# The low part of the gate/up weight tiles made by VectorE instead of GpSimd, in a fused AdaLN feed-forward kernel

### What is the reference?

```python
# layer 0: x (8,128,512), F = 1376, one LoRA adapter (rank 16) for each of the 8 batch rows
gate = x @ W_gate.T + 0.5 * (x @ A_gate[i].T) @ B_gate[i].T
up   = x @ W_up.T   + 0.5 * (x @ A_up[i].T)   @ B_up[i].T
act  = silu(gate) * up
down = act @ W_down.T + 0.5 * (act @ A_down[i].T) @ B_down[i].T
x    = x + down @ kernel + bias + (adapter mixed for each row, and a shared one)(down)
# layer 1: a 512x512 weight picked for each row, then base weight + top-2 of 8 LoRA experts
y    = x @ weight[j].T
x    = x + y @ W_base.T + b_base + experts(y)
```

### What does the change do?

The function that makes a gate/up tile's low part moves from GpSimd's program to VectorE's, with the same wait and the same signal. On VectorE it stands at the head of each trip, before the product of that trip; the tile for the second half's first trip comes after the split of that half's x. Only the four quarter pieces of the very first tile stay on GpSimd.

```diff
 # GpSimd
-            def split_gu(t, s):
-                pool.wait_ge(gu_hi, t + 1)
-                sub(gu_tile(s, LO), raw_gu[:, s, :], gu_tile(s, HI)).then_inc(gu_lo, 1)
...
             for h in range(HALVES):
-                split_gu(FT * h + 1, 1)
                 if h == 0:
                     make_constants()
                     for t in range(FT):
-                        if 0 < t < FT - 1:
-                            split_gu(t + 1, (t + 1) % 2)
                         split_wd(t, t, t % 2)
                         split_const(t, t % 2)
                 else:
                     split_wd(FT * h, 0, 0)
-                    split_gu(FT * h + 2, 0)
                     split_wd(FT * h + 1, 1, 1)
                     with pool.Fori(1, PAIRS) as i:
                         for s in range(2):
-                            split_gu(i * 2 + (FT * h + s + 1), 1 - s)
                             split_wd(i * 2 + (FT * h + s), i * 2 + s, s)
...
                     split_a(h + 1)
-                    split_gu(FT * (h + 1), 0)
 # VectorE
+            def split_gu(t, s):
+                dve.wait_ge(gu_hi, t + 1)
+                sub(gu_tile(s, LO), raw_gu[:, s, :], gu_tile(s, HI)).then_inc(gu_lo, 1)
...
                 if h == 0:
+                    dve.wait_ge(gu_lo, 1)
+                    split_gu(1, 1)
                     dve.wait_ge(small_in, 16)
                 split_b(t0, 0)
...
+                if h:
+                    split_gu(t0 + 1, 1)
...
                 def first_step(t):
+                    if 0 < t < FT - 1:
+                        split_gu(t + 1, (t + 1) % 2)
...
                     for t in (t0, t0 + 1):
+                        if t > t0:
+                            split_gu(t + 1, 0)
                         product(t)
...
                             t = i * 2 + (t0 + s)
+                            split_gu(t + 1, 1 - s)
                             product(t)
...
                     split_x(h + 1)
+                    split_gu(FT * (h + 1), 0)
```

### What did one profiled run look like?

One profiled execution on the slowest core, in us unless ns is written; L12 is line 12 of the kernel. 1 busy time (PEld: TensorE's weight loads), 2 busy tenths in 40 slices (PEclk: granted clock), 3 DMA queues, 4 the chain that ended last, 5 costly groups with the idle time before them and its releaser, 6 DMA issues.

```text
span 335.4 us, 4864 instructions
## 1 busy us (share of the span) xinstructions
PE 321.4 (96%) x1608; PEld 265.7 (79%) x1608; DVE 143.0 (43%) x234; ACT 152.6 (45%) x293; POOL 152.8 (46%) x133
## 2 busy tenths in 40 slices
PE   7987999999999999989999997999999999989996
PEld 5865888888888888868888885888888888877984
DVE  0547364677434433363845403323222124154553
ACT  4546544555355337565355404444443324566320
POOL 3449654465265235854503408443434410885200
PEclk9997999999999999999999997999999999999999
DMA  6666866755985303648112892725243800460003
GB/s 188 172 212 225 284 196 229 244 167 185 152 258 185 161 0 127 202 168 283 42 73 63 201 242 73 229 69 185 78 132 110 285 25 3 141 235 3 0 2 125
DMA packets 28725, 49.91 MB, mean 149 GB/s; under 512 B 4032, under 2 KB 16320, under 8 KB 27424
## 3 DMA queue, kind: packets, MB, share of 16 engines
q1 hardware_dynamic: 27840, 46.76, 45.6%
q10 hardware_dynamic: 864, 2.88, 2.7%
HBM read 46.49 MB, written 3.15 MB: 148 GB/s over the span
## 4 chain that ended last, share of the span: by engine, by line
PE 80%; issue 6%; SPq 5%; DVE 4%; POOL 2%; DMA 1%; ACT 1%; POOLq 0%; DVEq 0%; ACTq 0%
PE ps_z L945 33%; PE ps_gate L945 18%; PE ps_up L945 18%; PE ps_td L945 5%; PE ps_x L945 5%; DVE da_hl L712 2%; POOL gu_hl L418 1%; SPq L253 1%; SPq L237 1%; DMA x_res<-in_consts 1%; DVE x_res L851 1%; DVE x_res L939 1%; ACT da_hl L475 1%; SPq L259 1%; SPq L282 1%
## 5 line engine op out<-in xcount | busy, mean ns | idle before, releaser
L418 POOL TENSOR_TENSOR gu_hl<-gu_raw,gu_hl 128x1024 fp32r<-128x1024 f32 (+1 forms) x25 | 54.9, 2198 | 58.4 <-ACT gu_hl L475 58.3
L945 PE MATMUL ps_z<-da_hl 128*128 128x512 f32 x264 | 65.8, 398 | 0.0
L945 PE MATMUL ps_gate<-x_hl,gu_hl 128*128 128x512 f32 x252 | 62.8, 399 | 2.3 <-POOL gu_hl L418 2.3
L945 PE MATMUL ps_up<-x_hl,gu_hl 128*128 128x512 f32 x252 | 61.4, 392 | 0.0
L734 DVE TENSOR_TENSOR silu_act<-ps_up,silu_act 128x512 f32<-128x512 f32 x21 | 14.5, 691 | 106.8 <-PE ps_up L945 85.9
L945 PEld LDWEIGHTS ps_z<-da_hl 128*128 128x128 f32 x264 | 50.6, 192 | 11.4
L945 PEld LDWEIGHTS ps_gate<-x_hl,gu_hl 128*128 128x128 f32 x252 | 48.0, 192 | 13.0 <-issue 2.9
L945 PEld LDWEIGHTS ps_up<-x_hl,gu_hl 128*128 128x128 f32 x252 | 45.9, 188 | 9.1
L517 ACT ACTIVATE silu_act<-ps_gate 128x512 f32<-128x512 f32 x21 | 12.5, 597 | 53.3 <-PE ps_gate L945 53.3
L418 POOL TENSOR_TENSOR ad_hl<-ad_raw,ad_hl 128x64 fp32r<-128x64 f32 x22 | 8.0, 362 | 53.9 <-ACT da_hl L475 53.9
L475 ACT ACTIVATE da_hl<-silu_act 128x512 fp32r<-128x512 f32 x22 | 13.9, 631 | 37.4 <-DVE silu_act L734 37.4
(11 more groups left out here) (175 smaller groups left out, 458.5 us busy)
## 6 DMA issues: line engine op xcount, KB each, us to landing
gu_raw<-in_w_gu SPq DMA_DIRECT2D x21, 512.0 KB, 4.3
ring<-in_l_w SPq DMA_DIRECT2D x8, 1024.0 KB, 4.9
b_raw<-in_b_gu SPq DMA_DIRECT2D x88, 64.0 KB, 3.1
wd_raw<-in_w_d SPq DMA_DIRECT2D x22, 256.0 KB, 2.8
x_res<-in_consts SPq DMA_DIRECT2D x11, 256.0 KB, 3.2
ring<-in_lora_ab SPq DMA_DIRECT2D x4, 512.0 KB, 7.2
stage<-in_b_d SPq DMA_DIRECT2D x32, 64.0 KB, 2.2
b_own<-beff_out SPq DMA_DIRECT2D x16, 128.0 KB, 5.2
```

Source lines behind the costliest of these rows:

```text
L418: return nc.gpsimd.tensor_tensor(out_, whole, f32(hi), ALU.subtract)
L945: return nc.tensor.matmul(out_, w, m, start=start, stop=stop, skip_group_check=True)
```

### How long did it take before?

| what | before |
|---|---|
| median of 3 runs (lowest to highest) | 336.12 us (334.99 to 336.19) |
| profiled execution, its own time / span | 337.25 us / 335.4 us |
| granted TensorE clock, mean | 0.989 |
| TensorE matmul (PE) busy | 321.4 us, 96% |
| VectorE (DVE) busy | 143.0 us, 43% |
| ScalarE (ACT) busy | 152.6 us, 45% |
| GpSimd (POOL) busy | 152.8 us, 46% |
| chain that ended last, by engine | PE 80%, issue 6%, SP queue 5%, DVE 4%, POOL 2% |

### What was expected?

TensorE, busy for 96% of the span, was taken to bound the kernel. Steady trips give nothing; at the second half's start +0.85 us load slip and -1.1 us low-part gain sum to about -0.2 us: 335.9 us, range 334.2 to 337.6.

### Did it help?

The kernel now needs 0.58% less time.

| | before | after |
|---|---|---|
| median of 20 runs (lowest to highest) | 335.9 us (333.92 to 338.38) | 334.14 us (331.44 to 336.79) |
| ratio after / before | | 0.9942, 95% interval 0.9916 to 0.9968 |
| profiled execution, its own time / span | 337.25 / 335.4 us | 334.55 / 332.7 us |
| VectorE / GpSimd busy | 143.0 / 152.8 us | 156.2 / 100.7 us |
| TensorE busy | 321.4 us | 319.1 us |

The change made the kernel 0.6% faster, about 1.9 us by the ratio. Single runs of either kernel lie over 4 us apart, so it takes many to see it.

What follows compares the result with a forecast made beforehand.

Steps and rivals of the forecast that it cites:

- Steady trips give nothing: Steady trips: TensorE waits for nothing and low parts are ready most of a trip early, so the move gains nothing there.
- VectorE has room for them: Steady trips: VectorE, 43% busy, has room ahead of its product for the moved subtractions.
- VectorE's price of 1.25 us for a low part: Each of the 21 moved subtractions would take an estimated 1.25 us on VectorE, against about 2.4 us on GpSimd.
- The start of the second half comes later: Second half's start: b split and b loads up to 1.25 us later; gate's adapter matmuls may wait some tenths, vanishing later.
- The late load slips by 0.85 us and eats most of the 1.1 us gained: Second half's late gate/up load: issue and landing slip 0.85 us; the faster low part gains 1.1 us before TensorE's start.
- The slowed matmuls after the wait stay: After TensorE's stall in the second half, twelve matmuls keep taking 4.60 us, unless the shorter wait spares them.
- The rival with VectorE paying GpSimd's 2.4 us (338.5 us): VectorE takes 2.4 us per moved tile, loads slip by that, stall gains nothing: 338.5 us; slower by over 0.5%: 0.15.

### Why was the prediction right in its place and wrong in its size?

The change moved the low part of the gate/up tiles from GpSimd to VectorE. It made the kernel 0.6% faster, 334.14 against 335.9 us, ratio 0.9942 (0.9916 to 0.9968). The prediction was 335.9 us, a gain of 0.2 us from about 336.1, with a range of 334.2 to 337.6; the measured time lies just under it.

The main cause: one gate/up tile, the fourth of the second half, stands in the SP queue behind 1 MB of stores and 1 MB of other loads. So it is issued late and lands some 9 us after its issue (8.8 us in the changed kernel, where the median of such loads is 4.4). TensorE then waits for that tile's high and low parts. The low part took 2.36 us on GpSimd and takes 1.23 us on VectorE, so TensorE's wait fell from 2.26 to 1.16 us; and after the shorter wait the granted clock stayed at 2.4 GHz, where before it had fallen to 1.2 GHz, so the gate matmuls and what follows them up to the adapter matmuls took 2.85 us instead of 4.44. That gave 1.59 us of the 2.19 us by which the changed kernel's trace is shorter in the second half.

- **Steady trips give nothing: right.** With everything moved except the eight tiles of the second half's loop, the late one among them, the ratio was 1.0033 (0.9995 to 1.0071); with only those eight moved it was 0.9953 (0.992 to 0.9986). That VectorE has room for them held as well: from the late tile's adapter matmuls to the end the two kernels differ by 0.02 us.
- **VectorE's price of 1.25 us for a low part: right.** The mean of 21 is 1.26 us, against 2.46 us on GpSimd. The Trainium skill, GPSIMD Engine Reference, section "Elementwise — side-by-side cycle accounting", states that GpSimd takes 1.96 times as long as VectorE for an fp32 add of 2048 elements; this case's traces agree, at 1.95 times for these subtractions of 1024 elements.
- **The start of the second half comes later: right.** Counted from the second half's first gate matmuls, the b loads started 1.14 us later, the adapter matmuls waited 0.26 us, and the second tile's gate matmuls came 0.47 us later. As forecast, this vanished in the wait for the late tile. With the late tile's load moved ahead of the stores in both kernels, so that there is no such wait, the change was left with this delay: its trace takes 0.48 us more from the second half's first gate matmuls to the end.
- **The late load slips by 0.85 us and eats most of the 1.1 us gained: too much in this execution.** The 1.1 us were right (2.36 against 1.23 us). Counted from the same point, the load was issued 0.96 us later (14.83 against 13.87), but ScalarE began on it only 0.55 us later (23.67 against 23.12), so -0.6 us was left to TensorE's start instead of -0.25. In the three traces with this same beginning of the second half (the change, the change with everything but the loop's tiles moved, the change with the loop's subtraction made twice) the landing slipped by 0.55, 0.91 and 0.07 us, and by 0.26 us with the loop's tiles alone moved, where nothing delays the issue. So the forecast size lies within what executions differ by; what makes them differ was not tried.
- **The slowed matmuls after the wait stay: wrong, and this is the step that failed.** The prediction named the way out ("unless the shorter wait spares them") and gave it no time in the sum. It was worth 1.59 us: the twelve matmuls took 3.01 us instead of 4.60, and the granted clock after the wait was 1.00 where it had been 0.50.

That the length of the low part counts, and not which engine is relieved, was tried by making VectorE subtract twice: 2.48 us, a wait of 1.93 us, the twelve gate matmuls at 4.59 us again, ratio 1.0027 (0.9989 to 1.0066). The traces place all of this in one stretch. From the second half's first gate matmuls to the late tile's adapter matmuls the kernel before takes 31.29 us, the change 29.08, the loop's tiles alone moved 28.79, everything but them moved 32.22, the subtraction made twice 31.44; from there to the end all five take 126.49 to 126.56 us. At this tile, in every profiled run, the length of the twelve matmuls goes with the wait ahead of them: 2.88 us after none, 3.01 and 3.00 after 1.16 and 1.34, and 4.59, 4.60 and 4.61 after 1.93, 2.26 and 2.68. The length of a wait does not decide it alone: near 25 us TensorE waited 2.95 us in the kernel before with that tile's load moved ahead of the stores, and the granted clock stayed at 1.00.

A trace is one execution, so the clock's share was also looked for over many, timed beside each other. The mean granted clock was 0.991 in 25 of the kernel before (mean time 335.95 us) and 0.994 in 12 with the loop's tiles alone moved (334.25 us). By a rough estimate 0.003 of a span of 335 us is 1.0 us, of the 1.7 us between these means. So the clock is the larger part of the gain there too, though less of it than the 1.59 of 2.19 us of the two traces.

That the late load is the root was tried by loading the tile ahead of the stores: the kernel before then took 332.88 us (ratio 0.9908, 0.9873 to 0.9943) and the one with the change 334.14 us (0.9922, 0.9889 to 0.9955), so the change showed no gain any more.

The rival with VectorE paying GpSimd's 2.4 us (338.5 us) did not come about in the changed kernel; imposed on the second half's loop, it took the gain away and cost nothing more that the interval shows.

### What carries over to other kernels?

Where an operand lands late, each step between the landing and the matmul is on the critical path, even if the same step is slack in every other trip: put that one step on a faster engine, or better, load it earlier, which here gave 3.4 us without the change. And when TensorE's wait ends in a stretch of lower granted clock, price that stretch as part of the wait: of the 2.19 us gained in the second half, 1.59 us were clock.

### What did the runs show of the hardware that was not expected?

The move cost VectorE less than the moved work. Its split of a 128x1024 adapter part fell from a mean of 2302 to 1217 ns once the gate/up subtraction was VectorE's own and came before it. In the kernel before three of these four splits started while GpSimd's gate/up subtraction ran; they took 2.58 to 2.81 us, and each ended 1.08 us after GpSimd's. The fourth started after it and took 1.22 us. These are the rows of VectorE's groups, before:

```profile
L712 DVE TENSOR_TENSOR l_hl<-ring,l_hl 128x1024 fp32r<-128x1024 f32 x4 | 9.2, 2302 | 2.5 <-ACT l_hl L475 2.4
```

and after:

```profile
L702 DVE TENSOR_TENSOR l_hl<-ring,l_hl 128x1024 fp32r<-128x1024 f32 x4 | 4.9, 1217 | 0.0
```

So VectorE took on 26.5 us of subtractions while its busy time grew by 13.2 us (143.0 to 156.2); these four splits are 4.3 us of the difference, and the rest is spread over other groups. The Trainium skill, SBUF — State Buffer, section "Who interferes with whom", states that a VectorE instruction with two SBUF inputs contends with a GpSimd instruction that reads SBUF; these traces agree (2.58 to 2.81 us beside GpSimd, 1.22 us after it), and no split of this kind is in the chain that ended last, before or after.
